# A deformable-convolution and linear-attention kernel: the output stage of an image moved into the first tiles of the next image, in 16 units instead of 8 chunks

### Which function is being tuned?

```python
# layer 0
x = x + deform_conv(gn(x), w_off, b_off, w_conv)      # bilinear samples at learned offsets, times sigmoid mask
# layer 1
xn = rms_norm(gn(x), g1)
q, k, v = split(einsum('oc,bchw->bohw', w_qkv, xn), 3, axis=1)
k = concat([mk, k]); v = concat([mv, v])              # memory keys and values
q = softmax(q, axis=-2) * scale; k = softmax(k, axis=-1)
context = einsum('bhdn,bhen->bhde', k, v)
out = einsum('bhde,bhdn->bhen', context, q).reshape(b, hidden, H, W)
o = einsum('oc,bchw->bohw', w_out, out) + b_out
x = x + o / max(norm(o, axis=1), 1e-12) * g2 * sqrt(C)
```

### Which lines change?

The output stage leaves `layer1`. It is done in 16 units of 256 pixels: the first four ahead of the next image's macro 0, two more after each of the small tiles g = 0 to 5, and the step that finishes the last one after g = 6; the last image of all has its 16 units one after another. One PSUM bank takes the turned result, where there were two pairs; two banks take `o`. SP stores chunk c at g = c, and loads the next image's chunks one by one along the loop, the first at g = 5 and then one in 24 steps. The statistics of the following image begin at g = 17, five steps apart (before: g = 3, six apart), since their staging buffers share memory with the output stage; the rest of `front` is six steps later.

```diff
+
+UP = 256
+NU = HW // UP
+AHEAD = 4
...
-INLINE, ALONE = Plan(3, 6, 54, 16), Plan(0, 1, 14, 7)
+INLINE, ALONE = Plan(17, 5, 60, 16), Plan(0, 1, 14, 7)
...
+
+    def units_with(g, end):
+
+        return range(min(end, AHEAD + 2 * g), min(end, AHEAD + 2 * g + 2))
...
-                if g == (0 if c < 2 else plan.stats + plan.gap * (c - 2) + 1):
+                if g == (max(0, plan.stats - 4) if c < 2 else plan.stats + plan.gap * (c - 2) + 1):
...
+                if i > 0:
+                    for c in range(NC):
+                        if g == c:
+                            output(i - 1, i - 1, c)
+                        if g == max(5, 2 * NJ * c - 8):
+                            sp.wait_ge(s(f"y_out{c}"), i * 16)
+                            load(i, c)
...
-        def output(i, image, c):
-            sp.wait_ge(s("y_ready"), i * NC + c + 1 + OPEN)
-            if i is not image:
-                stand(sp)
-            sp.dma_start(out[image].rearrange("h p n -> p h n")[:, :, c * CH:(c + 1) * CH],
-                         x[:, :, c * CH:(c + 1) * CH]).then_inc(s(f"y_out{c}"), 16)
-
         for i in range(ni):
             macros(i)
-            for c in range(NC + 1):
-                if c < NC:
-                    output(i, i, c)
-                if c >= 1 and i + 1 < ni:
-                    sp.wait_ge(s(f"y_out{c - 1}"), (i + 1) * 16)
-                    load(i + 1, c - 1)
+        for c in range(NC):
+            output(ni - 1, ni - 1, c)
...
+        O_STEPS = 2
+
+
+        def output_step(i, n):
+
+            if n < NU:
+                at = i * NU + n
+                cs = slice(2 * (n % 8), 2 * (n % 8) + 2)
+                ocn.at(at * O_STEPS)
+                dve.wait_ge(s("o_sqrt"), at + 1 + 2)
+                ocn.inc(nc.vector.tensor_scalar(c1[:, 4, cs], c1[:, 3, cs], 1e-12 / float(C) ** 0.5, None, ALU.max))
+                ocn.wait()
+                ocn.inc(nc.vector.reciprocal(c1[:, 5, cs], c1[:, 4, cs]))
+                ocn.wait()
+                if n >= 2:
+                    dve.wait_ge(s("o_turned"), at - 1)
+                for t in range(2):
+                    ins = nc.vector.tensor_scalar(odiag[n % 2][:, t * P:(t + 1) * P], ident32[:, :],
+                                                  c1[:, 5, cs.start + t:cs.start + t + 1], None, ALU.mult)
+                ins.then_inc(s("odiag_ready"), 1)
+            if n >= 1:
+                m, at = n - 1, i * NU + n - 1
+                dve.wait_ge(s("o_turned"), at + 1)
+                for h in range(NH):
+                    v = x[:, h, m * UP:(m + 1) * UP]
+                    ins = nc.vector.scalar_tensor_tensor(v, bank[BANK_T][:, h * UP:(h + 1) * UP], g2[:, h:h + 1], v,
+                                                         ALU.mult, ALU.add)
+                ins.then_inc(s("y_ready"), 1)
+
         def macros(i):
...
 
             last = i == ni - 1
+            if i > 0:
+                for n in range(AHEAD):
+                    output_step(i - 1, n)
...
                         coefficients_low(group_of(i, m + 1) + f, 1 - par, f)
                 sampled_low(i * (NM * NJ) + g, par, j)
+                if i > 0:
...
             hi = S[par][0][:, :, u, :, :].rearrange("p h k (y x) -> p h (k y) x", y=PR)[:, :, :, a:e]
             nc.scalar.activation(hi, src, ACT.Copy).then_inc(s("s_hi"), 1)
 
+
+        def output_unit(i, n):
+
+            at = i * NU + n
+            cs = slice(2 * (n % 8), 2 * (n % 8) + 2)
+            act.wait_ge(s("o_psum"), at + 1)
+            act.wait_ge(s("o_sqrt"), at - 2 + 1 + 2)
+            for t in range(2):
+                ins = nc.scalar.activation(sq[n % 2][:, t, 0:C], bank[BANK_U[n % 2]][:, t * C:(t + 1) * C], ACT.Square,
+                                           accum_out=c1[:, 6, cs.start + t:cs.start + t + 1])
+            ins.then_inc(s("o_squared"), 1)
+            act.wait_ge(s("o_squared"), at + 1)
+            nc.scalar.activation(c1[:, 3, cs], c1[:, 6, cs], ACT.Sqrt, scale=1.0 / C).then_inc(s("o_sqrt"), 1)
+            if n >= 3:
+                act.wait_ge(s("o_turned"), at - 2)
+            nc.scalar.activation(ow[n % 3], bank[BANK_U[n % 2]][:, :], ACT.Copy).then_inc(s("o_copied"), 1)
+
         def macros(i):
 
...
+            if i > 0:
+                for n in range(AHEAD):
+                    output_unit(i - 1, n)
             for g in range(NM * NJ):
                 m, j = divmod(g, NJ)
...
@@ -1352,6 +1387,28 @@
             if c1 == len(CONV):
                 ins.then_inc(s("conv_done"), 1)
 
+
+        def output_step(i, n):
+
+            if n < NU:
+                at = i * NU + n
+                pe.wait_ge(s("o_copied"), at - 2 + 1 + 2)
+                for t in range(2):
+                    ins = mm(bank[BANK_U[n % 2]][:, t * C:(t + 1) * C], q_soft[:, n * UP + t * P:n * UP + (t + 1) * P], m2,
+                             start=True, stop=True)
+                ins.then_inc(s("o_psum"), 1)
+            if n >= 1:
+                m, at = n - 1, i * NU + n - 1
+                pe.wait_ge(s("o_copied"), at + 1 + 2)
+                pe.wait_ge(s("odiag_ready"), at + 1)
+                pe.wait_ge(s("y_ready"), at + OPEN)
+                for h in range(NH):
+                    for t in range(2):
+                        ins = mm(bank[BANK_T][:, h * UP + t * P:h * UP + (t + 1) * P],
+                                 ow[m % 3][:, t * C + h * P:t * C + (h + 1) * P], odiag[m % 2][:, t * P:(t + 1) * P],
+                                 start=True, stop=True)
+                ins.then_inc(s("o_turned"), 1)
+
         def macros(i):
...
                     sample(i * (NM * NJ) + g, m, j)
+                    if i > 0:
+                        for n in units_with(g, NU + 1):
+                            output_step(i - 1, n)
                     if m >= 1:
```

More of the change, by code:

```diff
@@ L229, in deform_attention @@
     q_soft = carve(17696, HW, f32)
-    an = [carve(at, 1024, f32).rearrange("p (h n) -> p h n", h=NH) for at in (21792, 22816, 25888)]
+    an = [carve(at, 1024, f32).rearrange("p (h n) -> p h n", h=NH) for at in (21792, 22816)]
     sq = [carve(23840 + 1024 * n, 1024, f32).rearrange("p (h n) -> p h n", h=NH) for n in range(2)]
@@ L235, in deform_attention @@
     ekx = [carve(26912 + 512 * n, 512, f32) for n in range(2)]
-    odiag = [carve(26912 + 512 * n, 512, f32) for n in range(2)]
+    odiag = [carve(26912 + UP * n, UP, f32) for n in range(2)]
+    ow = [carve(21792 + 512 * n, 512, f32) for n in range(3)]
     kmx = carve(27936, 512, f32)
@@ L269, in deform_attention @@
     OPENED = ["xt_out0", "xt_out1", "far_used", "y_ready", "r_done", "r_act", "r_read", "sq_ready0", "sq_ready1",
-              "ek_ready0", "ek_ready1", "x1_ready", "far_a", "a_lo", "o_copied", "sq_used0", "sq_used1", "ctx_done0", "ctx_done1", "far_s_lo"]
-    OPENED2 = ["hx_read", "a_full", "conv_done", "off_ready", "o_sqrt"]
+              "ek_ready0", "ek_ready1", "x1_ready", "far_a", "a_lo", "sq_used0", "sq_used1", "ctx_done0", "ctx_done1", "far_s_lo"]
+    OPENED2 = ["hx_read", "a_full", "conv_done", "off_ready", "o_sqrt", "o_copied"]
     OPENED_NS = ["s_lo"]
@@ L277, in deform_attention @@
     BANK_F0, BANK_F1 = 6, 7
+    BANK_U, BANK_T = (5, 6), 7
     BANK_FAR = (0, 1, 6)
@@ L408, in _, with output @@
             load(0, c)
+        def output(i, image, c):
+            sp.wait_ge(s("y_ready"), i * NU + (c + 1) * (CH // UP) + OPEN)
+            if i is not image:
+                stand(sp)
+            sp.dma_start(out[image].rearrange("h p n -> p h n")[:, :, c * CH:(c + 1) * CH],
+                         x[:, :, c * CH:(c + 1) * CH]).then_inc(s(f"y_out{c}"), 16)
         def macros(i):
@@ L952, in layer1 @@
                                            ALU.add).then_inc(s("m2_ready"), 1)
[L954 to L979, removed]
         dve.wait_ge(s("zero_rows"), 16 * (ni + 1))
@@ L988, in _ @@
             layer1(i)
+        for n in range(NU + 1):
+            output_step(ni - 1, n)
         with dve.If(some_far(dve)):
@@ L994, in _ @@
                 layer1(i)
+                for n in range(NU + 1):
+                    output_step(i, n)
     @block.scalar
@@ L1083, in macros @@
                 sampled_high(i * (NM * NJ) + g, par, j)
+                if i > 0:
+                    for n in units_with(g, NU):
+                        output_unit(i - 1, n)
                 if not last:
@@ L1179, in layer1 @@
                     nc.scalar.activation(ek[u], ekx[u], ACT.Exp).then_inc(s(f"ek_ready{u}"), 1)
[L1181 to L1197, removed]
         front_alone(0)
@@ L1205, in _ @@
             layer1(i)
+        for n in range(NU):
+            output_unit(ni - 1, n)
         with act.If(some_far(act)):
@@ L1211, in _ @@
                 layer1(i)
+                for n in range(NU):
+                    output_unit(i, n)
     @block.tensor
@@ L1384, in macro @@
                     sample(i * (NM * NJ) + g, m, j)
+                    if i > 0:
```

(11 more changed lines are left out.)

### What does the profiler show before the change?

One profiled execution on the slowest core, in us unless ns is written; L12 is line 12 of the kernel. 1 busy time (PEld: TensorE's weight loads), 2 busy tenths in 40 slices (PEclk: granted clock), 3 DMA queues, 4 the chain that ended last, 5 costly groups with the idle time before them and its releaser, 6 DMA issues. The chain is left out here.

```text
span 4312.4 us, 86153 instructions
## 1 busy us (share of the span) xinstructions
PE 3822.6 (89%) x35313; PEld 3201.3 (74%) x35313; DVE 2996.6 (69%) x5937; ACT 2333.6 (54%) x4865; POOL 11.8 (0%) x21
## 2 busy tenths in 40 slices
PE   2699987999879998899988998889988999889988
PEld 1387766888678886788768887677876888769986
DVE  5777755777567775677757776677756777566756
ACT  0455555555555554555455554555545555455545
POOL 0000000000000000000000000000000000000000
PEclk8799988999899998999979999899988999899989
DMA  4333213332043320533205331153212432122211
GB/s 128 135 122 101 88 33 119 119 99 85 22 143 111 96 85 8 162 109 99 73 2 184 95 99 62 43 160 102 89 49 86 130 98 93 35 94 81 82 45 40
DMA packets 318651, 388.65 MB, mean 90 GB/s; under 512 B 20398, under 2 KB 251310, under 8 KB 317966
## 3 DMA queue, kind: packets, MB, share of 16 engines
q1 hardware_dynamic: 318250, 383.07, 28.0%
HBM read 314.11 MB, written 68.88 MB: 89 GB/s over the span
## 5 line engine op out<-in xcount | busy, mean ns | idle before, releaser
L1349 PE MATMUL bank<-work,wt 128*128 128x256 f16 x13824 | 1724.3, 272 | 37.7 <-DVE x L771 36.8
L1349 PEld LDWEIGHTS bank<-work,wt 128*128 128x128 f16 x13824 | 1325.6, 97 | 176.3 <-issue 30.2
L764 DVE TENSOR_TENSOR work<-bank,work 128x360 f16<-128x360 f32 (+1 forms) x1536 | 846.2, 553 | 259.7 <-ACT work L1068 248.5
L1372 PE MATMUL bank<-work 128*128 128x180 f16 (+1 forms) x9216 | 1006.8, 247 | 12.8 <-issue 10.9
L1068 ACT ACTIVATE work<-bank 128x360 f16<-128x360 f32 (+1 forms) x1536 | 747.8, 488 | 429.9 <-PE bank L1372 398.6
L1372 PEld LDWEIGHTS bank<-work 128*128 128x128 f16 x9216 | 785.6, 98 | 56.1 <-issue 27.0
L1054 ACT ACTIVATE work<-work 128x512 f16<-128x512 f32 (+1 forms) x640 | 375.5, 587 | 463.7 <-DVE work L741 463.5
L741 DVE SCALAR_TENSOR_TENSOR work<-work,bank 128x512 f32<-128x512 f32 (+1 forms) x640 | 402.4, 629 | 311.6 <-ACT work L1047 294.7
L1047 ACT ACTIVATE work<-bank,small 128x512 f32<-128x512 f32 (+1 forms) x640 | 409.9, 641 | 374.4 <-PE bank L1326 313.4
L749 DVE SCALAR_TENSOR_TENSOR work<-work 128x512 f16<-128x512 f32 (+1 forms) x640 | 406.5, 635 | 72.4 <-ACT work L1054 68.3
L1482 PE MATMUL bank<-wqkvt,work 128*128 128x384 f32 x1024 | 359.1, 507 | 3.0 <-ACT c L1147 3.0
(11 more groups left out here) (162 smaller groups left out, 3362.2 us busy)
## 6 DMA issues: line engine op xcount, KB each, us to landing
work<-xt_scratch SPq DMA_DIRECT2D x1536, 128.0 KB
work<-in_x_dram SPq DMA_DIRECT2D x64, 512.0 KB, 3.9
xt_scratch<-work SPq DMA_DIRECT2D x128, 256.0 KB, 3.3
x<-in_x_dram SPq DMA_DIRECT2D x64, 512.0 KB, 5.1
out_dram<-x SPq DMA_DIRECT2D x64, 512.0 KB, 3.3
work<-in_x_dram SPq DMA_DIRECT2D x48, 640.0 KB, 4.2
work<-in_x_dram SPq DMA_DIRECT2D x16, 576.0 KB, 4.7
x<-in_L_conv_w_conv_dram SPq DMA_DIRECT2D x1, 2304.0 KB, 11.1
```

What stands on the lines that cost most here:

```text
L764: nc.vector.tensor_tensor(lo, src, hi, ALU.subtract).then_inc(s("s_lo"), 1)
L1349: ins = mm(bank[BANK_O][:, oh * MP:(oh + 1) * MP].rearrange("p (u n) -> p u n", u=MB), wt[:, k * NH + half, a, oh * P:(oh + 1) * P], S[par ...
L1372: ins = mm(dst, xt[:, u, t, a * C + h * P:a * C + (h + 1) * P], src, start=h == 0 and (a, b) == (0, 0), stop=(a, b) == PASSES[-1], skip_gr ...
```

### What were the times without the change?

| what | value |
|---|---|
| time, median of 3 | 4304.91 us (4303.28 to 4310.38) |
| the profiled execution: its own time, its span | 4314.23 us, 4312.4 us |
| granted TensorE clock, mean over the span | 0.942 of full speed |
| busy share: PE, DVE, ACT | 89%, 69%, 54% |
| L977, added to `x` in the output stage, 512 columns, one chunk | 1.40 us for two |
| L771, the same form of add with 256 columns | 475 ns mean of one |
| L1068 and L764, one small tile on ACT and DVE | 488 ns and 553 ns mean |
| L1047 and L741, one group of coefficients on ACT and DVE | 641 ns and 629 ns mean |

### Faster or slower?

Change in run time: +0.80%.

The changed kernel takes 4347.6 us (median of 4 runs, 4345.9 to 4349.2), the kernel before 4307.65 us beside it. The ratio is 1.0080, with a 95% interval of 1.0064 to 1.0096: slower by about 34 us by that ratio, by 40 us as the two medians stand, where 33 us less had been forecast.

The account below looks back on a forecast made before the run. The prediction took the boundaries to be held up by a queue that idles PE, with units limited by a ring of steps and one turned bank. 42 us saved less 9 us for the last image gave 4272 us, between 4235 and 4303.

Parts of the forecast that it names:

- a small tile with two output units: At the boundary between images: one small tile with its coefficients and two units of the output stage, estimated at 6 us.
- the first boundary: From m2 ready to macro 1's first convolution: 11.5 + 36 + 1.5 + 7, 56 us against 62.1 us.
- PE's idle 10 us behind the statistics' load: In macro 0 of the next image: PE idle 10.21 us while DVE waits for the first statistics tile; removed.
- a unit of the last image, alone: In the last image's output stage: each of 16 units without small tiles between takes about 2.6 us.
- Its price for the last stage: Last image: 16 units alone at about 2.6 us instead of 8 chunks in 35 us, some 9 us more.
- A slow first unit: Ahead of the next image's macro 0: four units with their slow first one take about 11.5 us.
- 6 us less at each of seven boundaries: Between images: the closed hole and overlapped waits save 6 us at each of seven boundaries, 42 us.
- its strongest counter-case: At the boundaries: in-order engines make a two-unit tile last 7.8 us, 5 us longer each, about 4349 us; slower 0.09.

### Why was the prediction wrong?

**The main cause.** The change makes the kernel slower, 4347.6 us against 4307.65 us, because the preparation of the next image (`front`) was moved by six small tiles, which put DVE's work for it just ahead of the add that frees the convolution's only PSUM bank (the memory that PE writes its results to) at the end of a macro, and put the low part of the offsets, which PE's next step of `front` (`spread_out`) waits for, just behind that add. PE waited 1.08 us in a hit of the first kind and 1.30 us in one of the second. This is shown from both sides: the kernel before with that one number moved from 54 to 60 and nothing else took 1.0102 times its time, with 37.5 us more inside the macros; the changed kernel with the number at 58 took 4316.9 us, no different from the kernel before (1.0009, 0.9995 to 1.0024), with 33.3 us less inside the macros than with 60. Moving it from 54 to 58 in the kernel before cost nothing (0.9982), so it is not lateness: 54 and 58 use the same positions in a macro of 12 tiles, 60 uses others. In the profiled executions 46.4 us more inside the macros and 11.5 us more at the end outweigh the 20.8 us that the boundaries and the 4.9 us that the start gave back.

**What the prediction had right.** It said that a small tile with two output units takes 6 us and the first boundary 56 us instead of 62.1; they took 5.7 us and 55.5 us. It said that PE's idle 10 us behind the statistics' load would go; they went. It said that a unit of the last image, alone, would take about 2.6 us; in the steady part of that stage it took 2.48 us, as the starts of every second turn in the timeline of the changed kernel show:

```profile
4320.18 1.13 PE L1407 MATMUL bank<-work 128*128 128x128 f32 x8 [0.19 <-DVE x L818]
...
4325.14 1.13 PE L1407 MATMUL bank<-work 128*128 128x128 f32 x8 [0.20 <-DVE x L818]
```

Its price for the last stage, 9 us more, does not follow from its terms: 16 units at 2.6 us are 41.6 us, 6.6 us more than the 35 us of 8 chunks. Measured are 11.5 us, and the size that was missed is the start: windows of the changed kernel up to the fifth turn and from there to the last, then one of the kernel before, with the granted clock behind POOL:

```profile
4293.50:4308.07 14.57, 11.81 (x44) 9.45 (x45) 5.73 (x23) 8.21 (x30) 0.00 (x0) 0.65 0.10 37
4308.07:4337.83 29.76, 23.08 (x141) 18.26 (x141) 19.32 (x72) 17.43 (x68) 0.00 (x0) 1.00 0.29 107
4272.70:4304.00 31.30, 26.89 (x177) 24.36 (x177) 17.86 (x62) 23.17 (x89) 0.00 (x0) 1.00 0.27 101
```

Twelve turns take 29.76 us, the four before them with the first projections 14.57 us, at a clock of 0.65 where the old stage had 1.00. A slow first unit stands in the prediction's sum for the boundary and not in that for the last image.

**Step that failed, first: the sum ended at the boundary.** The prediction counted 6 us less at each of seven boundaries and 9 us more at the end, and took the rest of an image as unchanged. The later `front` was in the diff; of it the prediction used only that the statistics leave macro 0. In place of that zero stand +46.4 us: the span of the sixteen adds rose from 348.2 to 355.0 us in each image that prepares another, and stayed at 288 us in the last image, which prepares none. In the kernel before, 60 in place of 54 alone cost 37.5 us there; so much of it is the position of `front`. Most of the remaining 9 us are a position too: begun at 17 and five apart, the seventh chunk's statistics stand in the last small tile of a macro, ahead of the same add, once in each image. In the changed kernel:

```profile
795.98 1.27 DVE L646 BATCH_NORM_STATS2 stats<-work 128x6 f32<-128x512 f32 x2
...
797.17 0.86 DVE L785 SCALAR_TENSOR_TENSOR x<-bank,wall,x 128x256 f32<-128x256 f32 x2
...
798.17 1.25 PE L1384 MATMUL bank<-work,wt 128*128 128x256 f16 x10 [0.88 <-DVE x L785]
```

The wait for the add comes 71 times there, 59.8 us in all, and 64 times, 53.7 us, in the kernel before with `front` at 60 and the statistics where they were: seven times and 6.1 us more. Moving the statistics alike in the old order, with `front` at 58, added the same seven times and 6.1 us. No run put the statistics on other small tiles with the start at 17, so this part is read from the waits and not tried.

**Step that failed, second: one boundary stood for seven.** The 6 us were read at the first boundary, the longest of all: from m2 ready to the first add it takes 81.2 us there before the change, and 73.8 to 79.1 us at the others. The last boundary has no statistics to wait for, and there the change gives nothing (73.8 us before, 74.3 after). Over seven boundaries the change gains 20.8 us, 3 us each, not 42 us. The idle time of 8 to 11 us at the other six is gone, but 7 to 8 us of waiting for DVE's add in the single turned bank stand in its place. And part of the 3 us goes with the clock: where the stretch had a granted clock of 0.93 before and after, it took 75.3 and 76.0 us before and 74.4 to 74.7 us after, about 1 us less; the four that took 77.5 us and more before had 0.88 to 0.89. What set the clock is not shown.

**The other side.** The prediction gave 4349 us as its strongest counter-case, if a small tile with two units took 7.8 us. The time came within 2 us of that, but by another way: the small tiles kept to 5.7 us.

**Where the gain of the overlap went.** The Trainium skill, Perfetto Trace Analysis, section Optimization Strategy, says that where the most-contended engine changes over time, performance may be improved by interleaving the regimes. This case's trace agrees for the boundary in a small part only, 6.6 us less at the first and 3 us on the mean, and not all of that is overlap: with the statistics moved (and `front` at 58) and the output stage left in place, the boundary shortened by 2.0 us of the 3.6 us that the change gives on the mean of images 1 to 6. There PE met, by the program, the next transfers of the same queue, with a wait of up to 5.6 us for source tiles. The overlap by itself is seen best between two runs that both have the statistics from 17 and `front` at 58, one with the old output stage (4321.1 us) and one with the new (4316.9 us): 3.1 us less over seven boundaries, 10.8 us more behind the last image. In time they differ by 0.1%, and their ranges of 10 runs overlap (4314.9 to 4329.0 and 4309.7 to 4328.0), so that no gain of the overlap as a whole is shown.

The same section of the Trainium skill says that a gap that repeats on the engine that should be saturated can mean too few buffers for the next tile. The trace agrees in kind: the wait for the add comes 71 times in the changed kernel, 59.8 us in all, and the convolution has one bank. A second bank was not tried, and the same bank with `front` at 58 had the wait 36 times, 45.2 us in all.

### What carries over to other kernels?

When a diff moves a periodic schedule, compute its position modulo the period of the loop that it runs in (its place within one round of the loop), and list what each engine then does in the slot before the operation that frees a single buffer; the shift is not free because it is small. Sum the change over the whole loop, and measure a steady stretch by a mark that occurs once in a period, with a stretch that lacks the moved work beside it. And read every boundary, not the first: here the first had twice the gain of the mean, and the last had none.

### What did the runs show that was not expected?

The stretch with the convolutions repeats to 0.3 us: from first to last add the seven images of the kernel before took 348.2 to 348.5 us. The boundaries do not: 73.8 to 81.2 us in the same execution. In the kernel before with the statistics out of macro 0, the shorter of the first six boundaries are those with the higher granted clock (windows of 62.08 us from m2 ready at the first and the second boundary; the column after POOL is the clock):

```profile
679.17:741.25 62.08, 49.55 (x385) 43.33 (x386) 38.06 (x96) 39.62 (x122) 0.00 (x0) 0.95 0.54 179
1201.31:1263.39 62.08, 49.71 (x344) 42.81 (x345) 35.57 (x93) 37.12 (x118) 0.00 (x0) 0.87 0.55 178
```

The first of them took 73.9 us to the first add, the second 77.8 us; PE was busy as long, and got through 385 matmuls in the one and 344 in the other. Part of the spread between boundaries thus goes with the clock and not with the order of the work; what set the clock differently at equal programs was not settled.
